# The second attention of a two-layer transformer: one order of units for all engines, or a table for each engine

**Trace summary.** The page is one execution under the profiler, slowest core; times in us unless marked ns, Lnnn a source line. Parts: engine busy times, 40 slices in busy tenths (PEclk is TensorE's granted clock), DMA queues, the critical chain, the costliest instruction groups (busy, mean ns, idle before and its releaser), DMA issues.

```text
span 1531.4 us, 26335 instructions
## 1 busy us (share of the span) xinstructions
PE 1455.0 (95%) x8801; PEld 862.3 (56%) x8801; DVE 1075.1 (70%) x3430; ACT 939.8 (61%) x2448; POOL 737.8 (48%) x1260
## 2 busy tenths in 40 slices
PE   4999999999999999989999999999999999998999
PEld 2433443434337899965565655656565555654666
DVE  5999999998963777557667677676767767674333
ACT  4578877877785333436757577566757767573221
POOL 7424556655545643544636354463635434443322
PEclk9999999999999999999999999999999999999999
DMA  7266555445425565720000000000000000020422
GB/s 144 55 155 143 120 138 135 98 114 145 125 72 188 185 228 182 259 91 1 15 1 15 1 8 9 1 15 1 15 1 10 7 1 2 1 56 0 98 69 55
DMA packets 70600, 113.39 MB, mean 74 GB/s; under 512 B 18857, under 2 KB 35114, under 8 KB 70458
## 3 DMA queue, kind: packets, MB, share of 16 engines
q0 software_dynamic: 33104, 61.73, 16.5%
q1 hardware_dynamic: 36928, 49.19, 10.8%
q10 hardware_dynamic: 434, 0.79, 0.2%
HBM read 71.86 MB, written 39.91 MB: 73 GB/s over the span
## 4 chain that ended last, share of the span: by engine, by line
PE 63%; DVE 22%; ACT 9%; issue 3%; POOL 2%; ACTq 0%; DMA 0%; POOLq 0%; DVEq 0%
DVE mx L1760 8%; PE bank L1373 6%; ACT ar L1600 6%; PE pS L1340 6%; PE bank L1353 5%; PE bank L1184 4%; PE pS L1155 4%; PE bank L1382 4%; PE pS L1259 4%; PE bank L1273 4%; PE pS L1260 3%; PE bank L1421 3%; PE bank L1310 3%; PE bank L1325 3%; PE bank L1175 2%
## 5 line engine op out<-in xcount | busy, mean ns | idle before, releaser
L2442 POOL TENSOR_SCALAR ar<-ar,rd 128x512 f32<-128x512 f32 (+3 forms) x512 | 263.9, 534 | 294.5 <-DVE rd L2175 294.1
L1600 ACT ACTIVATE ar<-ar,nm 128x512 f32<-128x512 f32 (+3 forms) x512 | 284.9, 558 | 168.1 <-DVE nm L2166 168.0
L1760 DVE TENSOR_REDUCE mx<-pS 128x1 f32<-128x512 f32 x512 | 322.2, 681 | 30.9 <-PE pS L1155 30.8
L2166 DVE CUSTOM_DVE_ANT_0 ar<-pS,maskf 128x512 f32<-128x512 f32 (+3 forms) x512 | 228.3, 483 | 15.3 <-PE pS L1340 13.2
L1510 ACT ACTIVATE ar<-bank 128x512 f32<-128x512 f32 x342 | 196.3, 599 | 53.2 <-PE bank L1175 50.2
L1155 PE MATMUL pS<-all_r 64*128 64x512 f32 x512 | 214.1, 487 | 6.3 <-DVE mx L1760 4.2
L1353 PE MATMUL bank<-identr,all_r 128*128 128x128 f32 x1280 | 200.5, 286 | 13.4 <-ACT ar L1610 6.9
L1353 PEld LDWEIGHTS bank<-identr,all_r 128*128 128x128 f32 x1280 | 132.8, 142 | 113.8 <-issue 78.6
L1155 PEld LDWEIGHTS pS<-all_r 64*128 64x128 f32 x512 | 90.5, 192 | 150.6 <-DVE mx L1760 143.9
L1340 PE MATMUL pS<-ar 64*128 64x512 f32 (+3 forms) x1024 | 173.7, 458 | 0.8 <-DVE ar L2157 0.8
L1373 PE MATMUL bank<-ar 128*64 128x512 f32 (+3 forms) x1024 | 152.0, 439 | 0.6 <-ACT ar L1610 0.6
(11 more groups left out here) (304 smaller groups left out, 2630.6 us busy)
## 6 DMA issues: line engine op xcount, KB each, us to landing
rows_in<-zrow SPq DMA_DIRECT2D x16, 1024.0 KB, 5.4
ar<-gd SPq DMA_DIRECT2D x16, 512.0 KB, 6.6
all_r<-dk POOLq DMA_DIRECT2D x56, 128.0 KB, 3.7
dk<-xT SPq DMA_DIRECT2D x21, 256.0 KB, 3.2
dq<-xT SPq DMA_DIRECT2D x16, 256.0 KB, 4.1
rows_out<-ar SPq DMA_DIRECT2D x32, 128.0 KB
all_r<-dq POOLq DMA_DIRECT2D x28, 144.0 KB, 3.7
all_r<-dq POOLq DMA_DIRECT2D x28, 128.0 KB, 3.4
```

What stands on the lines that cost most here:

```text
L1600: S.activation(p, p, ACT.Exp, bias=nm1[:, c:c + 1], scale=-1.0, accum_out=den1[:, c:c + 1]).then_inc(*s_e1.inc(u, a))
L1760: V.tensor_reduce(mx[Gr % 2][:, col:col + 1], bS[n % 3], AX.X, ALU.max, negate=True).then_inc(*s_mx.inc(Gr, c))
L2166: V.tensor_tensor_reduce(pr_[pi][:, 0:w], pS[u % 2][:, 512 * a:512 * a + w], maskf[:, 512 - w:512], -0.125, 3e38, ALU.add, ALU.min, accum_ ...
L2442: G.tensor_scalar(p, p, rd1[:, c + a:c + a + 1], 1.0, ALU.mult, ALU.mult).then_inc(*s_p1.inc(u, a))
```

**Timings so far.**

| what | us |
| --- | --- |
| three runs | 1544.02, 1537.54, 1543.50; median 1543.50 |
| profiled execution: span | 1531.4 (the page gives no time around it) |
| TensorE busy | 1455.0 |
| VectorE busy | 1075.1 |
| ScalarE busy | 939.8 |
| GpSimd busy | 737.8 |
| second attention, first scores to the first product of the last layer | 676.8 to 1386.2 |

**Task.**

```
def _L1_attn_ref(x, W_K, W_Q, W_V, W_O):
    K = jnp.einsum('bpd,ihd->biph', x, W_K)
    Q = jnp.einsum('bpd,ihd->biph', x, W_Q)
    V = jnp.einsum('bpd,ihd->biph', x, W_V)
    scores = jnp.einsum('biph,biqh->biqp', K, Q)
    scores = jnp.where(mask[None, None, :, :], scores, NEG_INF)
    attn = jax.nn.softmax(scores / np.sqrt(d_head), axis=-1)
    z = jnp.einsum('biph,biqp->biqh', V, attn)
    ...
```

**Change tried.** Each engine gets an order of its own for the units of a round, from a table with one row for even and one for odd rounds. The loop makes the pieces of a round, and lists each unit once for every engine that has it in its row, with the engine's name; each engine then takes the units that carry its name or none. N1 of an odd round is taken by VectorE and GpSimd in the round that follows (N1-1). What the units compute, their buffers and their semaphores stay as they are; the order in which the uses of `misc` follow each other is TensorE's. `schedule()` gives every unit outside the second attention the name None, so there all engines keep the one order.

```diff
+ROUND = {
+    "PE": ("S0 S1 T00-1 H0 T01-1 H1 I B T10-1 T11-1",
+          "S0 S1 T00-1 T01-1 V-2 T11-1 T10-1 I B"),
+    "DVE": ("N1-1 C1 C0 M0 H0 T01-1 N0 M1 B T11-1 H1 I A N1",
+           "C0 M0 T01-1 M1 N0 A C1 T11-1 I B"),
+    "ACT": ("A T00-1 X00 X01 X10 T10-1 B X11 H1 I",
+           "X00 T00-1 X01 X10 T10-1 I B A X11 V-2"),
+    "POOL": ("C0 N1-1 C1 N0 N1 A",
+            "C0 N0 A C1"),
+    "SP": ("B A",
+          "B A"),
+}
...
     for x in range(NU // 2 + 5):
         b, k = x // 16, x % 16
-        u, p, z = 2 * x, 2 * x - 2, (x - 3) // 2
-        now, old = x < NU // 2, 0 <= p < NU
-        if now:
-            if k == 8 and b + 2 < NB:
-                back = returned(b + 2)
-            add("scores1", u)
-            add("scores1", u + 1)
-            add("soft", u)
-            add("exp1", u, 0)
...
+        now = x < NU // 2
+        if now and k == 8 and b + 2 < NB:
+            back = returned(b + 2)
+        pieces = {"I": taken(first_v1, x) if x < 2 else [], "B": taken(beside_round, k, b) if now else []}
+        for n in range(2):
+            pieces["C%d" % n] = taken(next, back, None) if now else []
+        pieces["A"] = taken(after_round, k, b) if now else []
+        for engine, rounds in ROUND.items():
+            for token in rounds[x % 2].split():
+                for unit in part(token, x, pieces):
+                    units.append((*unit, engine))
...
-        for kind, key in order:
-            if kind in mine:
+        for kind, key, engine in order:
+            if kind in mine and engine in (None, "PE"):
                 mine[kind](*key)
```

More of the change, by code:

```diff
@@ L552, in schedule, with part @@
     back = returned(1)
+    def part(token, x, pieces):
+        name, late = token.split("-") if "-" in token else (token, "0")
+        y = x - int(late)
+        kind, n = name[0], name[1:]
+        if kind in "CAI":
+            return pieces[name]
+        if kind in "BV":
+            z = (y - 1) // 2
+            if kind == "B":
+                return pieces["B"]
+            return [("values", (z, kb)) for kb in range(4)] if y % 2 and 0 <= z < NU // 4 else []
+        if not 0 <= y < NU // 2:
+            return []
+        u = 2 * y
+        if kind == "H":
+            r = 8 * (y // 16) + y % 16 // 2 + 1
+            return [("heads", (r // 8, r % 8, int(n)))] if y % 2 == 0 and r < 8 * NB else []
+        if kind == "S":
+            return [("scores1", (u + int(n),))]
+        if kind == "M":
+            return [("soft", (u + int(n),))]
+        if kind == "N":
+            return [("norm", (u + int(n),))]
+        return [({"X": "exp1", "T": "turnp"}[kind], (u + int(n[0]), int(n[1])))]
@@ L553, in schedule, with taken, first_v1 @@
+    def taken(make, *args):
+        n = len(units)
+        make(*args)
+        got = units[n:]
+        del units[n:]
+        return got
+    def first_v1(x):
+        for t in (2 * x, 2 * x + 1):
+            add("v1", 0, t, 0)
+            add("v1", 0, t, 1)
     for x in range(NU // 2 + 5):
         b, k = x // 16, x % 16
-        u, p, z = 2 * x, 2 * x - 2, (x - 3) // 2
-        now, old = x < NU // 2, 0 <= p < NU
-        if now:
-            if k == 8 and b + 2 < NB:
-                back = returned(b + 2)
-            add("scores1", u)
-            add("scores1", u + 1)
-            add("soft", u)
-            add("exp1", u, 0)
-            r = 8 * b + k // 2 + 1
-            if k % 2 == 0 and r < 8 * NB:
-                add("heads", r // 8, r % 8, 0)
@@ L610, in schedule @@
                 pass
-    return units
+    return [unit if len(unit) == 3 else (*unit, None) for unit in units]
 def program(nc, T, out):
@@ L617, in of @@
     def of(*kinds):
-        if len(kinds) == 1:
-            return [key for kind, key in order if kind == kinds[0]]
-        return [(kind, *key) for kind, key in order if kind in kinds]
+        found = dict.fromkeys((kind, *key) for kind, key, engine in order if kind in kinds)
+        return [unit[1:] if len(kinds) == 1 else unit for unit in found]
     PE, DVE, ACTE, POOL, SP = (Engine(e) for e in (nc.tensor, nc.vector, nc.scalar, nc.gpsimd, nc.sync))
@@ L795, in program @@
     misc_uses = []
-    for kind, key in order:
+    for kind, key, engine in order:
+        if engine not in (None, "PE"):
+            continue
         if kind == "k" and key == (0,):
@@ L1099, in sync_program @@
                 "gates_in": gates_in, "down": down}
-        for kind, key in order:
-            if kind in mine:
+        for kind, key, engine in order:
+            if kind in mine and engine in (None, "SP"):
                 mine[kind](*key)
@@ L1641, in scalar_program @@
                 "gate": gate}
-        for kind, key in order:
-            if kind in mine:
+        for kind, key, engine in order:
+            if kind in mine and engine in (None, "ACT"):
                 mine[kind](*key)
@@ L2223, in vector_program @@
                 "weigh1": weigh1, "gate": gate, "down": down}
-        for kind, key in order:
-            if kind in mine:
+        for kind, key, engine in order:
+            if kind in mine and engine in (None, "DVE"):
                 mine[kind](*key)
@@ L2456, in pool_program @@
                 "fetch": fetch, "norm": norm, "gate": gate}
-        for kind, key in order:
-            if kind in mine:
+        for kind, key, engine in order:
+            if kind in mine and engine in (None, "POOL"):
                 mine[kind](*key)
```

**Forecast.** TensorE at its own pace was taken as the bound, so only its waits could go: 22.1 us gained less 6.5 lost at the start is 15.6, from 1543.5 to 1527.9, say 1528 us; range 1517 to 1541.

**Outcome.** The kernel now needs 0.79% less time.

The changed kernel takes 1528.4 us (median of four runs, 1525.4 to 1530.5) where the kernel before, run beside it, takes 1541.3: a ratio of 0.9921, 95% interval 0.9906 to 0.9936, by the means of four runs each 12.2 us less. It was forecast at 1528, faster. The profiled execution took 1526.9 us, of which 1525.4 are its span. Busy times hardly moved; the chain that ended last did, from ScalarE and VectorE to TensorE.

The account below looks back on a forecast made before the run.

Parts of the forecast that it names:

- the last rival: Hidden waits in TensorE's own steps: 4.06 and 4.70 us are no floor, 23 us more go, 1506 us; chance 0.02.
- the rival of a larger gain: First round costs only 4 us and small left-out waits, as in odd rounds, go too: 1521 us; chance 0.11.
- ScalarE takes the copy T00 before the exps: Round 4: T10's transposes no longer wait for ScalarE's copy; 0.98 us gone, ends 0.5 and 0.98.
- TensorE puts T00 between the scores and H0: Rounds 6 and 8: H0's bank gets more time, waits of 0.66 and 0.43 us go; ends 0.5 together and 1.09.
- ScalarE copies turn1 before X11: Rounds 6 and 8: the copy H0 waits for comes earlier; part of the same 0.66 and 0.43 us.
- doesn't hold T11's copy and the small units: VectorE's second reciprocal N1, moved to the next round's head or the round's end, no longer delays these; no size of its own.
- T11 "just in time": Round 4: VectorE's copy of T01, still behind M0 and H0's copy, comes in time for T11, so no wait remains.
- TensorE's order priced at nothing: TensorE changing its kind of work in another order costs nothing; ends plus and minus 6 us.
- M1 behind N0, GpSimd's gathers around its norms: M1 of even rounds covered by 0.6 us; gathers in rounds 8 to 11 at most 7.5 us per batch; both priced nothing.
- The last even round's 1.50 us: In the last even round TensorE stands 1.50 us for one more copy behind X00; that wait goes too.
- The start: Very first round: M0 waits for a gather, 8.2 us; round 1 returns 1.63; 6.5 us lost, ends 4 and 8.2.
- The ring: Exps, reciprocals and maxima form one closed chain through a pair of rounds, M0 after N1: slower, 1559 us; chance 0.09.

Follow-up runs that it names:

- pe_before: Kernel before with the new orders on VectorE, ScalarE and GpSimd from round 2 on, TensorE in the old order: 1530.0 us, ratio 0.9901.
- c_last: Changed kernel, but in round 0 of the stage VectorE takes its two combine pieces last instead of first: 1520.2 us, ratio 0.9871.
- x11_n1_late: Kernel before, in even rounds ScalarE's X11 moved behind the beside-work's and T10's copies, VectorE's N1 behind its own: 1540.0 us, ratio 0.9962.
- x11_n1_late_odd: Kernel before, ScalarE's X11 and VectorE's N1 moved behind the beside-work and late copies in even and odd rounds: 1549.9 us, ratio 1.0027.
- swap_t01: c_last, and in even rounds without beside-work VectorE copies T01 ahead of the heads' block: 1515.4 us, ratio 0.9844 to the kernel before.
- all_own_x2: Changed kernel with rounds 0 and 1 of the stage in the old order, all engines' new orders from round 2 on: 1519.7 us, ratio 0.9865.

**Why the prediction was right, and where its steps were not.**

**The sum.** Forecast were 22.1 us of waits gone, 6.5 lost at the start, 15.6 less in all. The stage shows 21.0 gone and 8.57 lost: 12.4. The sizes hold; the cause given for most of the gain does not. That 1528 was met to within 1 us is in part luck: the gain was 3 us smaller than forecast, and the base of 1543.5 that it was taken from was some 2 us higher than the 1541.3 of the four runs. (In the last rival, 15.6 and 23 from 1543.5 give 1505, not 1506.)

**The waits of even rounds.** Forecast for batch 3: 0.51, 0.98, 0.66 and 0.43 (2.58). Measured: 0.52, 0.63, 0.66 and 0.50 (2.31), and 0.65 more in the other rounds, chiefly rounds 1, 2, 5 and 7, which the rival of a larger gain had in part named. So the near agreement of 21.0 with 22.1 is luck too: waits that were left out made up for those counted too high. The step that failed is the one that reads a bracket as the cause: "ScalarE takes the copy T00 before the exps" for round 4, and for rounds 6 and 8 "TensorE puts T00 between the scores and H0" and "ScalarE copies turn1 before X11". With ScalarE in the old order round 4 is 4.41 and round 6 is 4.88, as in after; only round 8 keeps 0.13 of its wait. With TensorE's new order alone every one of these rounds is as long as before or longer. What the prediction said of VectorE in one clause, that N1 "doesn't hold T11's copy and the small units", was the cause, and its own trace had the rows: ScalarE's 1.78 us of idle time for VectorE at X00. The step on round 0 (H0's copy sooner since no combine stands ahead of M0) held: 0.52, and 5.46 where the combine stays.

**T11 "just in time"** was wrong by 0.23 us, which made round 4 4.42 instead of 4.06; the swap that takes the wait away brings 4.03. A wait on VectorE's copy (line 2182, now 2206) where one on ScalarE's had been was among the prediction's own signs of being wrong.

**TensorE's order priced at nothing.** Alone it costs 0.24%; beside the other new orders it is worth 0.0036 of the ratio (0.9901 against 0.9865), some 5.5 us (by batch 3, 0.81 us a batch). By the ratios both lie within the 6 us either way that were left for it. But VectorE's order with the old ones of TensorE, ScalarE and GpSimd stands at 0.9861 and takes 85.99 us for batch 3, where pe_before takes 86.66: what TensorE's order is worth there, the new orders of ScalarE and GpSimd had cost. Which of the two, no run separates.

**M1 behind N0, GpSimd's gathers around its norms**, priced at nothing: odd rounds of after start with no wait for VectorE in the rows read, and rounds 8 to 11 are 4.88, 5.54, 4.89 and 4.80 against 5.38, 5.58, 4.89 and 4.73. At most 0.07 us there is lost.

**The last even round's 1.50 us** came in small part. The last two rounds of the stage took 15.53 us before and 15.54 after, but both executions hold a stretch below full clock there (0.83 granted from 1370 to 1380 in each). The even one of the two went from 4.06 to 3.36 us: the wait of 1.50 is gone, and two others stand in its place. TensorE of after, then of c_last, which has the same orders there:

```profile
1366.98 0.36 PE L1377 MATMUL bank<-identr,all_r 128*128 128x128 f32 x2 [0.47 <-POOL ar L2466]
1367.60 0.34 PE L1377 MATMUL bank<-identr,all_r 128*128 128x128 f32 x2 [0.26 <-DVE ar L2206]
...
1376.05 4.06 PE L1397 MATMUL bank<-ar 128*64 128x512 f32 x16 [0.56 <-ACT ar L1634]
```

```profile
1370.46 2.37 PE L1400 MATMUL bank<-ar 128*64 128x512 f32 x16 [0.56 <-ACT ar L1637]
```

c_last, whose clock stayed at 1.00 there, takes 13.85 us for the two rounds, so 1.7 of after's 15.54 were the clock. x11_n1_late, with the old waits in the last round and full clock, takes 10.26 for that round where before took 11.47, so some 1.2 of before's were the clock too. What the new orders gained over the two rounds is then about 0.5 us, an estimate from these rows.

**The start.** The gather was forecast to land 7.85 us after the stage's first scores (684.6 against 676.75); VectorE's first add began 7.87 after them (690.89 against 683.02). M0 was put 8.2 us later; it began 9.17 us after the scores instead of 1.28, 7.9 later, and round 1 gave back 2.0 where 1.63 was forecast. What was missing is the 2.78 us of the halved clock.

**The rivals.** The ring did not close: M0 of even rounds, behind N1, begins 1.16 to 1.66 us into the round in after, and rounds with one v1 unit are at 4.88, TensorE's pace. The Trainium skill, page "PSUM — Partial Sum Buffer", section "Engine vs sequencer instructions", has VectorE's queue strictly first in, first out. These traces agree: M0 never passed N1 or A, and what that cost is the 2.74 us of x11_n1_late_odd. Hidden waits: no kernel of this study went below 4.01 us for an even round without v1 (but the next to last round of the stage, which makes no heads), 4.87 with one, and 4.67 for an odd round. The Trainium skill, page "Perfetto Trace Analysis", section "Identifying the Most-Contended Engine", takes LDWEIGHTS busy, with the share of peak arithmetic, and not matmul busy time, as the measure of how close TensorE is to its limit; read so, 57% leaves much. The runs show 21.0 us of rounds in after and 25.4 of the stage in swap_t01 (684.0 for 709.5); whether other work than a new order could take more, none shows.

**What to carry to other kernels.**

A bracket names the engine that ended a wait last, not the one that caused it: before moving work on that engine, look at what that engine stood for just before, and follow it until an engine is found that waits with other work behind it. Here that was one reciprocal of 0.17 us, queued early for a result that came 0.8 to 1.0 us later; moved behind the work that did not need it, it gave nearly the whole gain alone. A steady table of orders needs its first rounds checked by themselves: a piece that costs nothing in the steady state (a combine whose gather landed long ago) can stand for a transfer at the start, and one changed row there was worth 8 us.

**What was not expected of the hardware.**

After TensorE had stood idle for some time in its wait of 8.73 us, its granted clock fell to 0.50 (690.5 to 700.5), and a pair of passes of 512 columns took 2.08 us instead of 1.13; with matmuls in that gap it stayed at 1.00.

Shorter gaps were followed by the same, but not always. all_own_x2 runs rounds 0 and 1 in the order of before. There TensorE stood 0.84, 0.87 and 1.75 us; then its clock was 0.50 (695.5 to 698.5), a pair took 2.04 us, and the two rounds took 18.64 us. The kernel before, with gaps of 0.84, 0.88, 1.63 (this one in the earlier trace rows) and 1.25 us in the same rounds, ran on at 1.00 and took 18.31. In c_last, gaps of 1.63, 0.15 and 0.88 us in round 1 were followed by pairs of 2.04 us, and rounds 0 and 1 took 20.88. In the last round of the stage before and after had such a stretch and c_last had none. What decides between the two cases is not shown by these runs; what it cost here, the 1.2, 1.7 and 2.8 us above, is as much as some of the differences between these kernels.
